# Four graph layers in one kernel: weighted values from PSUM on VectorE, the first norm's rstd applied late, a new order

## The chip, the cores and the metric

The kernel runs on the 8 cores of one Trainium2 chip, two graphs of 16 on each core, with no traffic between the cores. The metric is the device time of the slowest core in microseconds, as the median of several runs.

## The reference

Each graph has 512 nodes with 128 features and a 512x512 matrix `adj`. Four blocks follow one another, each with a norm over the features, a relu, a graph layer and a residual:

```
h = relu(layernorm(x))
x = x + L0(h, adj)      # attention: h@W, 4 heads of 32, e_dst[i] + e_src[j], leaky_relu,
                        # only where adj > 0.5, softmax over j, sum of weights * values
h = relu(layernorm(x));  x = x + L1(h, adj, adj)   # 7 relations: A@HW, A^T@HW, shifted, own; max over them; + b
h = relu(layernorm(x));  x = x + L2(h, adj)        # (A + I) normed by degrees, relu
h = relu(layernorm(x));  x = x + L3(h, adj)        # second norm with gamma and beta, Laplacian, softplus
```

In a row of the attention without an edge the softmax is uniform, so the mean of all values stands there.

## The kernel before, in words

Every core holds its two graphs (g = 0 and 1) in SBUF. The nodes lie in four tiles of 128 partitions (T = 4). "Half" h means tiles 0-1 or 2-3, and every norm is worked in halves. The order of each engine's work is written out by hand as a list of calls at the end of its block. Each engine works its list strictly in order and the engines meet at counting semaphores.

The first stage, which the change touches most, runs so for each graph:

- VectorE: statistics of x (L837, L844, L850). GpSimd raises var + eps to the power -0.5 (`deviation`, L357). VectorE then writes z0 = (x - mean) * rstd (`apply0`, L863).
- TensorE transposes z0 (L1236). ScalarE copies it out of PSUM with a relu and sums the columns on the way (L628). TensorE multiplies by the weights W and by the two score vectors (`project`, L1246) and, with the column sums, gives the mean of the values (L1249). Between these steps it runs six matmuls whose result nobody reads (`keep_busy`, L1231), after eight more at the start (`warm_up`, L1226).
- The weights that `project` needs are ready only after the small product `score_weights` (L1220), which waits for the transfer of `heads_sb`.
- VectorE copies the scores out (`scores`, L874) and finds the smallest (L878). TensorE spreads it (`top_rows`, L1258), VectorE reduces it (`top_score`, L883) and forms relative scores (`relative`, L889, L890), and ScalarE takes two exponentials of them, the high and the low weight (`weights`, L640, L641). ScalarE also copies the values out of PSUM to `hv` and the mean to `mean` (`projected`, L633, L635).
- The values times the high weights (`hi_values`) and times the low weights (`low_values`) are made from `hv`: for graph 0 on VectorE (L901) and GpSimd (L383), for graph 1 both on GpSimd (L404, L383). Each call treats all four tiles of two heads (q = 0 or 1).
- The fp32 products are kept as three bf16 parts. The first is a view of the product. `rest_of_values` subtracts it (L908 on VectorE for graph 0, L411 on GpSimd for graph 1) and `last_of_values` (L914) subtracts the second. TensorE runs every product with these parts three times.
- `edge_marks` (L869) turns adj into fp8 marks. ScalarE compares the scores for each head (`sides`, L657, four instructions for each head of each graph, into one of two buffers), after TensorE has spread them with four transposes (`dst_rows`, L1277). VectorE combines side and edge (`head`, L922).
- TensorE sums over the edges: `no_edges(g, q)` (L1293, 48 matmuls) and `head(g, h)` (L1305, 48 matmuls). VectorE forms numerators and denominators (L930 to L955), attention (L960) and x1 (L967). GpSimd makes the part for rows without edges and adds bias (L418, L423, L375).

The second stage needs h1 of graph 0 (`apply1`, L974), its transpose (L1330), two 512-wide products with the matrix (L1344 `product_ath`, L1337 `product_ah`), their copies by ScalarE (L683 to L691), the sums of rows and columns (L666, L674, spread by L1322), and for each of four blocks `relation` (L1361 to L1365). VectorE takes the maximum (L979). Three small bf16 rows `c_rows` are brought there through DRAM by SyncE after `edge_parts` on GpSimd (L390 to L396). The third and the fourth stage have linear products (L1380, L1403), products with the matrix (L1389, L1414), transposes (L1372, L1395) and the evaluation in five pieces.

SyncE's list of transfers: half of x of graph 0, x of graph 1, `edge_in`, adj transposed of graph 0, `last_sb`, adj transposed of graph 1, rows, adj of both graphs, weights, and the two trips through DRAM. ScalarE issues the other half of x and `heads_sb`.

Of the kernel before, what the change touches and what calls it, by code (L numbers as in the profile page):

```python
# [29 lines left out]
P = 128  # L30
# [44 lines left out]
def graph_kernel(nc, x, adj, adj_t, mask, rows, heads, w1_nodes, edges_in, b1, last_in, out):  # L75
    ctx = ExitStack()
    with ctx:
# [67 lines left out]
        h0_sum = each("h0_sum", [P, 1])  # L145
# [3 lines left out]
        mean = each("mean", [P, F])  # L149
# [6 lines left out]
        a2 = each("a2", [P, T, HEADS])  # L156
        val = each("val", [P, T, HEADS, VAL])
# [55 lines left out]
        def sums_of(g, q, a):  # L213

            return bank(g, B_HEADS[q][a])[:, 0:4 * VAL].rearrange("p (b h v) -> p b h v", b=2, h=2)

        def words(tile):
# [4 lines left out]
        B_HEADS = ((1, 2), (0, 3))  # L222
# [7 lines left out]
                     (bank(far, 1), bank(far, 2), bank(far, 0), bank(far, 3)))  # L230
# [28 lines left out]
        (xb_ok, h0t_ps, h0t_sb, proj_ps, hv_ok, sd_ok, low_s_ok, top_ps, top_ok, rel_ok, d_top_ok, d_low_ok,  # L259
# [3 lines left out]
                "xb_ok", "h0t_ps", "h0t_sb", "proj_ps", "hv_ok", "sd_ok", "low_s_ok", "top_ps", "top_ok",  # L263
                "rel_ok", "d_top_ok", "d_low_ok", "b_ok", "a2_ok", "low_val_ok", "lo_ok", "edges",
                "side_ok", "pos_ok", "pos_used", "low_ok", "num_ok", "empty_ok", "den_ok",
                "rden_ok", "att_ok", "xe_ok", "xf_ok", "x1_ok"))
        z0_ok = [sem(f"z0_ok{g}") for g in range(GRAPHS)]
# [72 lines left out]
        def _(pool):  # L340
# [10 lines left out]

            def deviation(n, g, h):
# [25 lines left out]
            def low_values(g, q):  # L378

                hs, cut = slice(2 * q, 2 * q + 2), slice(2 * q * HF, (2 * q + 2) * HF)  # L380
                pool.wait_ge(b_ok, nth(g))
                pool.wait_ge(hv_ok, nth(g))
                G.tensor_tensor(val[g][:, :, hs, GRP:GRP + HF], hv[g][:, :, cut].rearrange("p t (h f) -> p t h f", h=2),  # L383
                                val[g][:, :, hs, GRP + HF:VAL].broadcast_to([P, T, 2, HF]), ALU.mult).then_inc(low_val_ok, 1)

# [13 lines left out]
            def hi_values(g, q):  # L399

                hs, cut = slice(2 * q, 2 * q + 2), slice(2 * q * HF, (2 * q + 2) * HF)
                pool.wait_ge(b_ok, nth(g))
                pool.wait_ge(hv_ok, nth(g))
                G.tensor_tensor(val[g][:, :, hs, 0:HF], hv[g][:, :, cut].rearrange("p t (h f) -> p t h f", h=2),  # L404
# [1146 lines left out]
```

## Time and profile before

| | us |
|---|---|
| median of 3 runs | 103.74 (103.3 to 104.35) |
| profiled execution, its own time | 102.95 |
| its span on the slowest core (core 2) | 100.9 |
| spans of the eight cores | 97.5 to 100.9 |
| busy in core 2: TensorE, VectorE, GpSimd, ScalarE | 88.8, 78.8, 61.3, 50.8 |

The span goes from the first to the last instruction of a core. The execution's own time has 2.05 us more, which lies outside the instructions. Times in rows count from the start of the span; rows are of core 2 unless another core is named.

### The profile page before, as it was taken

Reading aid. Unit: us, or ns where it says so; the run is one execution under the profiler, and the core shown is the slowest. Engines: PE = TensorE matmul, PEld = TensorE weight load, DVE = VectorE, ACT = ScalarE, POOL = GpSimd, SP = SyncE. Lnnn points to the kernel's source line nnn. Section 1 sums busy time; section 2 is a strip of 40 time slices with the busy share of each in tenths; the row PEclk is TensorE's granted clock in tenths of the full one; section 3 lists DMA queues with packets and bytes.
Section 4 is the critical chain, followed back from the end, with each engine's and each line's share of the span. In section 5 each row is a group of like instructions: output and inputs, shape, how many; then the busy total and the mean of one; then the engine's idle time right before and its main releaser. Section 6 shows DMA issues by size and latency. Waiting matters only on the chain.

```text
span 100.9 us, 2634 instructions; the slowest of 8 cores (97.5 to 100.9 us)
## 1 busy us (share of the span) xinstructions
PE 88.8 (88%) x956; PEld 69.1 (68%) x956; DVE 78.8 (78%) x256; ACT 50.8 (50%) x128; POOL 61.3 (61%) x110
## 2 busy tenths in 40 slices
PE   2929999179999999999969999999999989999940
PEld 1214887079999999954346645566779979689940
DVE  0579298999989899996697990049999998994881
ACT  3103089929979999984192115200103314364990
POOL 4145505805997570789397989996950701989630
PEclk9997699995999999999999999999999999999999
DMA  1989979980200000000000000000000000000033
GB/s 37 180 280 280 332 220 373 340 306 28 104 6 12 4 8 0 6 3 0 0 0 0 0 0 0 6 0 3 0 0 0 0 6 0 0 0 0 0 104 104
DMA packets 2952, 6.92 MB, mean 69 GB/s; under 512 B 502, under 2 KB 1917, under 8 KB 2429
## 3 DMA queue, kind: packets, MB, share of 16 engines
q1 hardware_dynamic: 2653, 6.51, 20.2%
q10 hardware_dynamic: 288, 0.27, 1.3%
q8 instruction: 7, 0.11, 0.5%
q14 instruction: 4, 0.03, 0.1%
HBM read 6.24 MB, written 0.53 MB: 67 GB/s over the span
## 4 chain that ended last, share of the span: by engine, by line
PE 77%; DVE 8%; DMA 6%; ACT 4%; issue 2%; ACTq 0%; DVEq 0%
PE ps L1305 13%; PE ps L1389 7%; PE ps L1293 7%; PE ps L1337 7%; PE ps L1344 7%; DMA heads_sb<-in_heads 6%; PE ps L1414 5%; PE ps L1364 5%; PE ps L1361 4%; PE ps L1403 4%; PE ps L1362 3%; DVE rest L908 3%; PE ps L1246 2%; PE ps L1380 2%; PE ps L1277 2%
## 5 line engine op out<-in xcount | busy, mean ns | idle before, releaser
L357 POOL TENSOR_TENSOR rstd<-ve,half_neg 128x2 f32<-128x2 f32 x16 | 11.5, 729 | 15.5 <-DVE ve L850 15.4
L657 ACT ACTIVATE side<-ps,sd 128x512 fp8e4<-128x512 f32 x32 | 19.1, 710 | 2.3 <-DVE late L922 2.3
L979 DVE TENSOR_REDUCE hv<-ps 128x128 f32<-128x896 f32 x8 | 8.4, 1081 | 7.0 <-PE ps L1365 7.0
L1305 PE MATMUL ps<-val,late 128*128 128x66 bf16 x128 | 13.2, 196 | 0.0
L1305 PE MATMUL ps<-rest,late 128*128 128x66 bf16 x128 | 13.1, 197 | 0.0
L1305 PE MATMUL ps<-part_lo,late 128*128 128x66 bf16 x128 | 13.1, 196 | 0.0
L1305 PEld LDWEIGHTS ps<-val,late 128*128 128x128 fp8e4 x128 | 12.4, 99 | 0.0
L1305 PEld LDWEIGHTS ps<-rest,late 128*128 128x128 fp8e4 x128 | 12.3, 99 | 0.0
L1305 PEld LDWEIGHTS ps<-part_lo,late 128*128 128x128 fp8e4 x128 | 12.4, 99 | 0.0
L922 DVE SCALAR_TENSOR_TENSOR late<-side,edge 128x512 uint32<-128x512 uint32 x8 | 7.4, 929 | 0.1
L1293 PE MATMUL ps<-part_lo,edge 128*128 128x66 bf16 x64 | 7.4, 204 | 0.0
L1293 PE MATMUL ps<-rest,edge 128*128 128x66 bf16 x64 | 7.4, 206 | 0.0
L1293 PE MATMUL ps<-val,edge 128*128 128x66 bf16 x64 | 7.3, 204 | 0.0
L1414 PEld LDWEIGHTS ps<-rest,adj_tr 128*128 128x128 f32 x64 | 7.2, 192 | 0.1
L1414 PE MATMUL ps<-rest,adj_tr 128*128 128x128 f32 x64 | 7.3, 275 | 0.0
L1337 PE MATMUL ps<-adj_tr,h 128*128 128x512 f32 x16 | 7.3, 599 | 0.0
L702 ACT ACTIVATE val<-ps,scales 128x128 f32<-128x128 f32 x8 | 2.5, 366 | 9.5 <-PE ps L1389 9.5
L1344 PE MATMUL ps<-adj_in,h 128*128 128x512 f32 x16 | 7.2, 592 | 0.0
L1293 PEld LDWEIGHTS ps<-part_lo,edge 128*128 128x128 fp8e4 x64 | 6.6, 104 | 0.0
L1293 PEld LDWEIGHTS ps<-rest,edge 128*128 128x128 fp8e4 x64 | 6.6, 104 | 0.0
L1293 PEld LDWEIGHTS ps<-val,edge 128*128 128x128 fp8e4 x64 | 6.6, 104 | 0.0
L1389 PE MATMUL ps<-att,adj_tr 128*128 128x128 f32 x48 | 6.5, 275 | 0.0
(162 smaller groups left out, 257.0 us busy)
## 6 DMA issues: line engine op xcount, KB each, us to landing
adj_tr<-in_adj_t SPq DMA_DIRECT2D x2, 1024.0 KB, 10.2
adj_in<-in_adj SPq DMA_DIRECT2D x2, 1024.0 KB, 15.5
w_sb<-in_w_nodes SPq DMA_DIRECT2D x1, 448.0 KB, 16.9
out_y<-late SPq DMA_DIRECT2D x3, 128.0 KB, 1.8
x_in<-in_x SPq DMA_DIRECT2D x1, 256.0 KB, 5.9
b_sb<-in_b SPq DMA_DIRECT2D x1, 256.0 KB, 16.8
w_norm<-norm_dram SPq DMA_DIRECT2D x1, 256.0 KB, 4.2
last_sb<-in_last_in SPq DMA_DIRECT2D x1, 193.0 KB, 8.6
```

The lines of the kernel that those rows point to most:

```text
L357: G.tensor_tensor(rstd[n][g][:, cut], ve[n][g][:, cut], half_neg[:, cut], ALU.pow).then_inc(pow_ok[n], 1)
L657: last = A.activation(side[n % 2][:, t, :].rearrange("p (t n) -> p t n", t=T), scores, ACT.Sign, bias=sd[g][:, 0, h, t:t + 1], scale=-1.0, ...
L922: V.scalar_tensor_tensor(pos[g][h].rearrange("p t n -> p (t n)").bitcast(bits), words(side[side_no(g, h) % 2]), 1, words(edge[g]), ALU.log ...
L979: V.tensor_reduce(best[g][:, k, :], banks(g, B_REL[k], 2).rearrange("p a n -> p (a n)")[:, 0:RELS * F] .rearrange("p (r f) -> p f r", f=F) ...
L1293: mm(bank(g, B_HEADS[q][i // 2])[:, o:o + 2 * VAL].rearrange("p (h v) -> p h v", h=2)[:, :, GRP:VAL], edge[g][:, t, i * P:(i + 1) * P], pa ...
L1305: last = mm(bank(g, B_HEADS[q][i // 2])[:, o:o + VAL], pos[g][h][:, t, i * P:(i + 1) * P], parts[g][n][:, t, h, :], start=False, stop=(i % ...
L1337: last = mm(bank(g, B_AH), h1[g][:, t, :], adj_tr[g][:, t, :], start=(t == 0), stop=(t == T - 1))
L1344: last = mm(bank(g, B_ATH), h1[g][:, t, :], adj_in[g][:, t, :], start=(t == 0), stop=(t == T - 1))
L1361: mm(a[:, 0:2 * F], aht[g][:, blk], w1_sb[:, 0:2, :], start=True, stop=False, skip_group_check=True)
L1364: mm(b, h1t[g][:, blk], w1_sb[:, 4:7, :], start=True, stop=False, skip_group_check=True)
L1389: last = mm(bank(g, B_CONV + h)[:, i * F:(i + 1) * F], left, y2[g][:, t, :], start=(t == 0), stop=(t == T - 1))
L1414: last = mm(bank(g, b)[:, i * F:(i + 1) * F], adj_tr[g][:, t, i * P:(i + 1) * P], u3[g][:, t, :], start=(t == 0), stop=(t == T - 1))
```

## The change

- `apply0` becomes `center0`: z0 = max(x - mean, 0) with no rstd, so it waits for the statistics alone. The order of VectorE's first calls is new (both halves' statistics, then both centerings, then the variances).
- The rstd of the first norm, always positive, is applied later: `scores` multiplies the raw scores by it while it copies them, and a new small instruction `scaled_weights` makes `wr` = weights * rstd.
- `hi_values` and `low_values` are all on VectorE and read the projection straight from PSUM, times `wr`. The copy `hv` on ScalarE (L633) is gone. They, `rest_of_values` and `last_of_values` go by halves of the nodes with all four heads, where they went by pairs of heads with all tiles. `no_edges` is split the same way into two calls of 24 matmuls.
- ScalarE's copy of the transposed z0 loses its column sum. The sums come from TensorE: `column_sums_of_h0` multiplies z0 by the column rstd (eight products one column wide, for both graphs), `mean_rows` spreads them. Both stand in the middle of the attention's matmuls.
- All six `keep_busy` matmuls are gone. `h0_transposed(0, 0)` stands ahead of `score_weights`.
- The paddings (memsets of c_rows, shift_c, sum_cols) go from VectorE to GpSimd, between its second and third `deviation`.
- Graph 1's attention sums use the banks in the other order. Every engine's list is in a new order: `own_blocks(0)` on GpSimd comes right after the four first deviations, `edge_parts(2)` and `(3)` later, `degree_sums(1)` ahead of `deviation(1, 1, *)`; TensorE takes `h1_transposed` after the two products with the matrix; in the fourth stage the transposes and `laplace_linear` of graph 0 stand between the products of graph 1, and `laplace_product(0)` comes before the last `laplace_linear`s. SyncE's list is as it was.

The core of the diff:

```
-            def apply0(g, h):
-                dve.wait_ge(pow_ok[0], nth(2 * g + h))
+            def center0(g, h):
+                dve.wait_ge(mv_ok[0], nth(2 * g + h))
...
-                V.tensor_copy(sd[g][:]..., proj[:, :, :, F:COLS]).then_inc(sd_ok, 1)
+                V.tensor_tensor(sd[g][:]..., proj[:, :, :, F:COLS], rstd[0][g]..., ALU.mult).then_inc(sd_ok, 1)
...
+            def scaled_weights(g):
+                dve.wait_ge(b_ok, nth(g))
+                V.tensor_tensor(wr[g][:], val[g]...[:, :, :, :, HF], rstd[0][g]..., ALU.mult).then_inc(wr_ok, 1)
+            def hi_values(g, a):
+                dve.wait_ge(wr_ok, nth(g))
+                V.tensor_tensor(val[g][:, cut_of(a), :, 0:HF], projected(g, a),
+                                wr[g][:, cut_of(a), :, 0:1]..., ALU.mult).then_inc(hi_val_ok[g], 1)
...
+            def column_sums_of_h0():
+                pe.wait_ge(hi_val_ok[far], 2)
+                pe.wait_ge(low_val_ok, nth(far, 2, 2))
+                pe.wait_ge(pow_ok[0], GRAPHS * HALVES)
+                for g in range(GRAPHS):
+                    for t in range(T):
+                        last = mm(mean_ps[:, o:o + 1], z0[g][:, t, :], rstd[0][g][:, t:t + 1], ...)
...
-            def no_edges(g, q):
+            def no_edges(g, q, a):
                 pe.wait_ge(edges, nth(g))
-                pe.wait_ge(lo_ok, nth(g, q + 1, 2))
+                pe.wait_ge(lo_ok, nth(g, a + 1, 2))
```

VectorE's new list from the first scores to the first heads: scores(0), aggregate, low_scores(0), center0(1, 0), center0(1, 1), top_score(0), variance, relative(0), edge_sums, variance, low_relative(0), scaled_weights(0), edge_marks(0), hi_values(0, 0), low_values(0, 0), scores(1), rest_of_values(0, 0), low_scores(1), hi_values(0, 1), low_values(0, 1), last_of_values(0, 0), rest_of_values(0, 1), norm_rows, last_of_values(0, 1), head(0, 0).

## Rows read from the trace of the kernel before

**Rows 1.** Spans of the cores and mean granted TensorE clock.
```profile
core 2: 100.9 us, clock 0.966
...
core 6: 97.8 us, clock 1.000
```

**Rows 2.** Chain that ended last, core 2, to the first heads: start, us, what.
```profile
1.16 6.09 DMA heads_sb<-in_heads
...
10.08 2.10 PE ps L1246 x8
...
12.44 0.21 DVE sd L874
...
17.31 2.98 DVE rest L908
...
21.90 2.35 PE ps L1293 x48
24.25 2.18 PE ps L1305 x48
```

**Rows 3.** Stretches of core 2: share of engines, then granted clock, DMA share, GB/s.
```profile
9.00:10.00 1.00, 1.00 (x4) 0.15 (x1) 0.93 (x6) 0.69 (x2) 0.76 (x2) 0.50 0.96 240
...
18.00:20.00 2.00, 0.06 (x1) 0.00 (x0) 2.00 (x1) 2.00 (x4) 1.72 (x3) 1.00 1.05 346
...
24.00:25.00 1.00, 1.00 (x23) 1.00 (x21) 0.97 (x2) 1.00 (x3) 1.00 (x2) 0.50 0.00 0
```

**Rows 4.** Timeline of GpSimd in core 2.
```profile
18.47 1.25 POOL L375 TENSOR_TENSOR xb<-x_in,rows_sb 128x512 f32<-128x512 f32 x1
```

**Rows 5.** Timeline of VectorE in core 6.
```profile
15.69 1.38 DVE L908 TENSOR_TENSOR rest<-val 128x528 f32<-128x528 f32 x1
```

**Rows 6.** Chain that ended last in core 6.
```profile
9.37 1.19 PE ps L1246 x8
...
18.68 1.57 PE ps L1293 x48
```

**Rows 7.** Timeline of VectorE in core 2.
```profile
13.58 1.20 DVE L869 TENSOR_SCALAR edge<-adj_tr 128x2048 fp8e4<-128x2048 f32 x1
...
20.63 0.69 DVE L914 TENSOR_TENSOR part_lo<-rest 128x528 bf16<-128x528 f32 x1
...
23.34 0.70 DVE L908 TENSOR_TENSOR rest<-val 128x528 f32<-128x528 f32 x1
...
26.05 2.08 DVE L869 TENSOR_SCALAR edge<-adj_tr 128x2048 fp8e4<-128x2048 f32 x1
...
41.41 1.09 DVE L974 TENSOR_SCALAR h<-h,rstd 128x128 f32<-128x128 f32 x4
```

**Rows 8.** Groups of instructions, core 2: busy us, mean ns, idle before.
```profile
L429 POOL TENSOR_TENSOR adj_own<-adj_tr,ident 128x128 f32<-128x128 f32 x8 | 3.4, 454 | 0.0
...
L1389 PE MATMUL ps<-att,adj_own 128*128 128x128 f32 x16 | 3.2, 281 | 0.5 <-DVE att L994 0.5
...
L863 DVE TENSOR_SCALAR z<-x_in,mv,rstd 128x128 f32<-128x128 f32 x8 | 2.4, 340 | 0.3 <-POOL rstd L357 0.3
...
L930 DVE TENSOR_TENSOR low<-ps,a 128x132 f32<-128x132 f32 x8 | 2.0, 288 | 0.5 <-PE ps L1305 0.5
...
L901 DVE TENSOR_TENSOR val<-hv,val 128x256 f32<-128x256 f32 x2 | 1.2, 640 | 0.1
```

**Rows 9.** Chain of core 2 from the last head on.
```profile
42.89 0.47 PE ps L1330 x4
...
50.55 0.59 ACT aht L687
51.14 0.35 issue
...
75.55 1.79 PE ps L1389 x16
...
80.77 0.62 DVE att L994 x2
...
86.39 0.38 ACT h1t L709
```

More of the change, by code:

```diff
@@ L148, in graph_kernel @@
         hv = each("hv", [P, T, F])
-        mean = each("mean", [P, F])
+        mean = sb("mean", [P, GRAPHS, F])
         sd = each("sd", [P, 2, HEADS, T])
@@ L753, in _ @@
             sides(1, 0, 1)
+            column_sums_of_h0()
             sides(1, 1, 0)
             sides(1, 1, 1)
+            mean_rows()
             sides(1, 2, 0)
             sides(1, 2, 1)
+            low_weights(1)
             sides(1, 3, 0)
@@ L807, in _ @@
             V = nc.vector
-            def constants():
-                V.memset(c_rows[:], 0.0)
-                V.memset(shift_c[:], SHIFT)
-                for g in range(GRAPHS):
-                    V.memset(sum_cols[g][:, :, SUM_ROWS + PARTS:P], 0.0)
-                    last = V.memset(sum_cols[g][:, :, SUM_ROWS:SUM_ROWS + PARTS], 1.0)
-                last.then_inc(s_const, 1)
             def norm_rows():
@@ L1072, in _ @@
-            rest_of_values(0, 1)
-            last_of_values(0, 1)
+            edge_marks(1)
             head(0, 2)
-            edge_marks(1)
+            scaled_weights(1)
+            hi_values(1, 0)
+            hi_values(1, 1)
+            low_values(1, 0)
             low_sums(0, 0)
+            numerators(0, 0)
+            low_values(1, 1)
+            low_relative(1)
             head(0, 3)
-            numerators(0, 0)
             head(1, 0)
+            last_of_values(1, 0)
+            last_of_values(1, 1)
@@ L1226, in warm_up @@
                     mm(bank(1, 3), ident_b[:], ident_b[:].unsqueeze(1).broadcast_to([P, T, P]), start=True, stop=True)
-            def keep_busy(many):
-                for _ in range(many):
-                    mm(bank(1, B_PROJ + 1), ident_b[:], ident_b[:].unsqueeze(1).broadcast_to([P, T, P]), start=True, stop=True)
             def h0_transposed(g, h):
@@ L1248, in project, with column_sums_of_h0, mean_rows @@
                 last.then_inc(proj_ps, 1)
-                mm(bank(g, B_PROJ + 1)[:, 2 * COLS:2 * COLS + F], h0_sum[g][:, 0:1].broadcast_to([P, P]), w0c[:, 0:F],
-                   start=True, stop=True).then_inc(proj_ps, 1)
+            def column_sums_of_h0():
+                pe.wait_ge(hi_val_ok[far], 2)
+                pe.wait_ge(low_val_ok, nth(far, 2, 2))
+                pe.wait_ge(pow_ok[0], GRAPHS * HALVES)
+                for g in range(GRAPHS):
+                    o = GRAPHS * F + g
+                    for t in range(T):
+                        last = mm(mean_ps[:, o:o + 1], z0[g][:, t, :], rstd[0][g][:, t:t + 1], start=(t == 0), stop=(t == T - 1))
+                last.then_inc(h0_sum_ps, 1)
+            def mean_rows():
+                pe.wait_ge(h0_sum_sb, 1)
+                for g in range(GRAPHS):
+                    last = mm(mean_ps[:, g * F:(g + 1) * F], h0_sum[:, g:g + 1].broadcast_to([P, P]), w0c[:, 0:F],
+                              start=True, stop=True)
+                last.then_inc(mean_row_ps, 1)
             def top_rows(g):
@@ L1456, in _ @@
             product_ah(0)
+            h1_transposed(0)
+            sums_across(1)
             relation(0, 0)
```

384 lines of the change are left out of this document (193 added, 191 removed).

## The prediction

> **What bounds the kernel now.** I read the cores' spans first, then the chain of work that ended last, then the stretches with their clock, and at last the timelines around the places that these pointed to. The spans differ by more than 3 us between cores that do the same work: core 2 has 100.9 us at a mean clock of 0.966, core 6 has 97.8 us at 1.000 [rows 1]. The time is that of the slowest core, so the question is what core 2 has lost. In its chain, TensorE runs nearly without a break from the attention's first matmuls at 21.90 to 95.3 us, and only a few waits under 1 us stand in between. What comes before 21.90 is a chain of steps that wait for one another: the transfer of heads_sb to 7.25, the projection at 10.08, the scores at 12.44, and one VectorE instruction, L908, of 2.98 us [rows 2]. So there are two stages with different limits: a front of latency, up to about 24 us, and TensorE's own work from there.
>
> Two things in the front are special. L908 takes 0.70 us where nothing disturbs it [rows 7]. Of the 2.98 us, 2.3 are a wait: it ends at 20.29, 0.57 us after GpSimd has finished a run of instructions that ends with L375 at 19.72 [rows 4]. In core 6 the same instruction takes 1.38 us [rows 5]. And during that wait TensorE has next to nothing to do (0.06 us of the stretch 18 to 20); its clock is then at half, 1.2 instead of 2.4 GHz, in the stretch 24 to 25 [rows 3]. It was at half also in the stretch 9 to 10, behind the wait for heads_sb, which is why core 2's projection takes 2.10 us and core 6's 1.19 [rows 2, 6].
>
> **The change, part by part.** I work core 2 through.
>
> 1. Up to the scores. The centering no longer waits for rstd, so half of it is transposed before heads_sb lands. After 7.25 there remain score_weights (0.4), one pair of transposes (0.2), the 0.6 us copy and 0.1 of hand-overs: the projection starts at 8.6, not 10.08. It takes 1.19 at the full clock [rows 6], not 2.10, and the mean's product behind it (0.24) is gone. The scores start at 9.85, not 12.44. Their product with rstd needs GpSimd's powers, done about 2 us before. If the clock is at half here too, 0.9 is lost (a rival, below).
>
> 2. From the scores to the last part of the values. In the trace this is 12.44 to 21.25 (L914 starts at 20.63 and frees TensorE 0.62 later) [rows 2, 7], 8.8 us with the stall of 2.3, so 6.5 without. The new list has to reach both halves before the second `no_edges` call. It adds two more centerings (0.5 by the pace in which L863 comes, 0.24 to 0.34 [rows 8]), six tiny instructions (0.7), one more `rest` and one more `last` (0.6 each). hi and low for graph 0 are four reads of PSUM with 256 elements. L930 reads 132 elements from PSUM in 288 ns, and its pace is lower still [rows 8]; with 256, from 0.3 to 0.55; I take 0.35, so 1.4 in place of L901's two, 1.2. Sum: 6.5 + 0.5 + 0.7 + 1.2 + 0.2 = 9.1.
>
> 3. GpSimd beside it. It loses low_values, and the paddings are now off VectorE, where they were in idle time anyway: no gain, no loss. But `own_blocks(0)`, four instructions of 454 ns [rows 8], now falls on edge_marks(0) and rest_of_values(0, 0). edge_marks took 1.20 alone and 2.08 while GpSimd worked [rows 7]. Bounds: nothing, up to all four blocks, 1.8, and as much again for a second victim if they trade places, less what the PSUM reads cover; 0 to 2.7. I take 0.9 (that pair of rows) and 0.4 for the rest instruction: 1.3.
>
> So the last part is ready at 9.85 + 9.1 + 1.3 = 20.25. The first half of no_edges has run before that, the second half takes 0.8: the first head starts at 21.05 instead of 24.25 [rows 2]. The front gives 3.2 us. TensorE's longest idle time there is near 1.3 us (between the first transposes and heads_sb), shorter than the stretches that preceded either fall of the clock, so I count no half clock.
>
> What this trace shows of the stall is a wait until GpSimd is done; the reads of PSUM (L930) kept their duration beside a busy GpSimd. The Trainium skill ("SBUF — State Buffer", who interferes with whom) has it that a VectorE instruction with two SBUF inputs contends with a GpSimd one that reads SBUF, one with at most one such input outside the two-port modes does not, and whichever starts first goes first. The trace agrees (2.98 against 0.70, L930 unmoved). By that rule alone edge_marks(0), ahead of own_blocks by some 0.4 us, would lose nothing, and the sum would be 0.9 us lower than mine.
>
> 4. The attention on TensorE. From the first head to the end of the last: 24.25 to 42.89, 18.6 us [rows 2, 9]. Of that 0.6 was half clock (2.18 where 48 such matmuls take 1.57 [rows 2, 6]). The new list has inside it a fourth dst_rows (0.45), which was ahead of it, mean_rows (two products, 0.5) and column_sums_of_h0: eight fp32 products of one column, 16 passes with their weight loads. The trace has none so narrow. A pass with 128 columns comes each 0.112 us (16 in 1.79 [rows 9]), a bf16 pair with its load each 0.033 [rows 6]: 0.5 to 1.8. As the fp32 load is the likelier limit I take 1.4. Sum 18.0 + 0.45 + 0.5 + 1.4 = 20.4, to 41.45. That is 1.4 us earlier than before.
> Beside it VectorE has four more values instructions for graph 1 (1.4), two scaled_weights (0.3) and 0.2 more in hi; GpSimd loses six products. h1 of graph 0 was ready at 42.5 [rows 7], 0.4 us ahead of TensorE. It hangs on head(0, 3), which stands 0.5 us further from the end now; the cover stays, if thin.
>
> 5. relation(0, 0) now waits for the copy of h1's transpose, not that of aht; the 0.59 and 0.35 us [rows 9] in which TensorE stood still are partly filled by h1_transposed and sums_across(1), while one more copy is waited for. Between -0.5 and +0.4; I take 0.1 gained. c_rows arrives 2 to 3 us before it is wanted though edge_parts(2) and (3) are later.
>
> 6. Third and fourth stage. TensorE's waits for y2 (0.62) and for the copy glt (0.38) [rows 9] are now filled by graph 0's transposes and laplace_linear. With hand-overs 1.05 at most, nothing at least (then laplace_product(0) waits for u3); residual2(0, 1) stands ahead of conv_in(1, *), so not all is won: 0.8. The end behind the last matmul is the same.
>
> Sum: 1.4 + 0.1 + 0.8 = 2.3 us on core 2, to 98.6. Core 6, with no stall and no half clock, hardly moves (its front gain is spent on own_blocks and the narrow products), so the cores come together near 98. The execution's own 102.95 becomes 100.65; against the median of the runs (103.74, 0.77% above that execution) this is 101.4.
>
> **The rivals.**
> - A. The half clock comes in the front, as the keep_busy matmuls are gone. For: TensorE's work before 9 us is sparse, and one such fall is in the trace [rows 3]. Against: the longest gap is shorter. Price 0.9 in the projection and 0.3 around it: 102.6.
> - B. The lock stall comes back: VectorE waits for all four own_blocks, and TensorE idles 2 us again with a half clock after it. Stall 1.4 more than I took, clock 0.7 (part of 2.35 - 1.57): 103.5, no change. For: 2.98 was such a wait, for three instructions in a row [rows 2, 4]. Against: the PSUM reads don't wait.
> - C. VectorE becomes the bound of the attention, and the kernel is slower. It carries 1.9 us more there, and if it has to give GpSimd the lock as often as before, nothing of the front's gain arrives: h1 of graph 0, at 42.5 now [rows 7], would come at 42.5 + 1.9 + 1.3 = 45.7, and TensorE, which had its last head at 42.89, would start the next stage 2.8 later; less the 0.9 of steps 5 and 6, 1.9 slower: 104.85 against the execution's 102.95, 105.6 against the median. It decides as soon as h1 is later than the last head. Against: GpSimd's work in that stretch shrinks by six products of some 0.6 us.
> - D. No lock at all and narrow products at 0.5: 2.2 less than my sum, 99.2.
>
> **How the numbers follow.** Forecast (98.9 to 102.5) 0.60, A 0.12, B 0.13, C 0.08, D 0.07. A measurement of this kernel can tell about 1% from no change. Faster by more than that is under 102.7: nearly all of the forecast, D, and half of A, 0.72. Within 1%: B, the other half of A, the forecast's edge, 0.20. Slower: C, 0.08. The range leaves out C and the end of B: 99.2 to 103.4.
>
> **What would show it.** L908's first instruction at 0.7, at most 1.4 us, in all cores; the projection at 8 to 9 us; the first head near 21 us; spans within 1.5 us of each other; clock 1.00 from 5 us on; column_sums between 0.5 and 1.8; TensorE idle before L1403 gone. Wrong if the first head starts after 23, if TensorE waits for h1 of graph 0, or if edge_marks(0) takes 3 us.

## The result, and the profile after

The changed kernel takes 104.98 us (median of 19 runs, 103.58 to 109.16) where the kernel before takes 103.74 (19 runs, 102.38 to 104.95). The ratio is 1.0118, 95% interval 1.007 to 1.0165: slower by 1.2%, where 2.3% faster was forecast. A ratio compares only executions in the chip's faster state, while a time is the median of all, so a ratio need not be the quotient of two times. The profiled execution of the changed kernel took 103.75, with spans of 98.8 to 101.5 us. These are lines of the view of the cores:

```profile
core 1: 98.8 us, clock 0.991
core 2: 101.5 us, clock 1.000
...
core 4: 100.5 us, clock 0.976
core 5: 100.7 us, clock 0.963
```

Five cores are now above 100.6, and core 2 is the slowest again, as in [rows 1]. From the timelines of TensorE in every core comes this table (us; "block" is from the start of the first head to the end of the last; "stop" is the longest time in the block in which TensorE stands still):

| core | first head, block, last head: before | projection | first head | block | last head | stop |
|---|---|---|---|---|---|---|
| 0 | 20.1, 19.0, 39.2 | 2.18 | 22.1 | 21.1 | 43.2 | none |
| 1 | 22.4, 18.5, 40.9 | 1.19 | 17.6 | 23.3 | 40.9 | 2.3 |
| 2 | 24.1, 18.8, 42.9 | 2.18 | 22.5 | 21.1 | 43.6 | none |
| 3 | 24.0, 18.1, 42.1 | 2.18 | 20.5 | 22.6 | 43.1 | 1.6 |
| 4 | 20.7, 19.4, 40.1 | 1.19 | 18.2 | 24.6 | 42.8 | 2.1 |
| 5 | 23.2, 18.1, 41.3 | 2.18 | 20.9 | 22.0 | 42.9 | 1.0 |
| 6 | 20.1, 19.6, 39.7 | 1.19 | 17.8 | 23.3 | 41.2 | 2.3 |
| 7 | 22.2, 18.1, 40.3 | 2.18 | 21.9 | 21.2 | 43.1 | none |

Three things stand in it. Cores 1, 4 and 6 begin their heads at 17.6 to 18.2, about three microseconds earlier than forecast, and have nothing of it at the last head, which is no earlier than before. The other five have a projection of 2.18 us and begin late. And no block is shorter than 21.1, where 18.1 to 18.8 was usual without a stop. The longest block, 24.6 in core 4, has a half clock (1.2 instead of 2.4 GHz) behind its stop as well: the granted clock of its stretch 24.0 to 27.4 is 0.50.

The first loss, in the timeline of TensorE (start, us, what). Core 2, then core 1:

```profile
8.93 2.18 PE L1248 MATMUL ps<-heads_sb,h0t 128*128 128x136 f32 x8 [0.68 <-ACT h0t L623]
11.62 1.12 PE L1275 MATMUL ps<-ident,low_s 128*128 128x128 f32 x4 [0.51 <-DVE low_s L868]
```
```profile
6.87 1.19 PE L1248 MATMUL ps<-heads_sb,h0t 128*128 128x136 f32 x8 [0.68 <-ACT h0t L623]
8.57 0.65 PE L1275 MATMUL ps<-ident,low_s 128*128 128x128 f32 x4 [0.51 <-DVE low_s L868]
```

The same eight products take nearly twice as long (1.8 times). The wait ahead of them is the same. In core 0 the stretches (length, then busy time and count of PE, PEld, DVE, ACT, POOL, then granted clock) give the level: 0.50 of full speed, 1.2 GHz.

```profile
8.00:9.00 1.00, 0.66 (x4) 0.42 (x4) 1.00 (x7) 0.54 (x3) 1.00 (x4) 1.00 0.94 262
...
10.00:12.00 2.00, 1.51 (x7) 1.19 (x6) 0.45 (x5) 0.00 (x0) 0.00 (x0) 0.50 1.04 358
12.00:14.00 2.00, 1.98 (x8) 1.23 (x9) 1.57 (x8) 0.00 (x0) 0.00 (x0) 0.50 0.83 216
```

Cores 2 and 3 show a clock of 1.00 in this stretch and yet have the same long durations, so the row of the clock alone would hide it.

The second loss, in core 1: its waits on TensorE, and the stretches on both sides of the longest one.

```profile
PE ps L1315 <- issue: 2.3, 1, 2.3
```
```profile
0.00:21.30 21.30, 16.98 (x214) 12.25 (x214) 16.18 (x60) 11.68 (x25) 8.15 (x22) 1.00 0.88 272
21.30:23.50 2.20, 0.00 (x0) 0.00 (x0) 2.17 (x8) 2.20 (x5) 1.45 (x2) 1.00 0.27 88
```

TensorE has run 214 products with their weight loads, then none for 2.3 us, and it waits for nothing that the profile shows ("issue"). The stop is at product 214 in cores 1, 3, 4, 5 and 6. In the first microsecond of core 1's stop the queues of the DMA engines (packets, MB, share) hold this:

```profile
q1 hardware_dynamic: 121, 0.14, 40.5%
q8 instruction: 1, 0.02, 5.7%
```

The one packet of queue 8 carries 16384 bytes of instructions. It ends at 22.27, TensorE goes on at 23.56. In all five cores the stop ends 1.3 to 1.5 us after that packet.

The third loss is the block itself. The narrow products take 1.7 us, 0.105 for each of 16 (engine, operation, count: shortest, median, longest in ns, first and last start), core 2:

```profile
L1259 PEld LDWEIGHTS ps<-rstd,z x16: 186/192/192, 28.2 to 29.9; 128*128 128x128 f32 x16
L1259 PE MATMUL ps<-rstd,z x16: 242/250/250, 28.2 to 29.9; 128*128 128x1 f32 x16
```

What the change was to do on VectorE it did. Timeline of VectorE, core 2, against [rows 7]:

```profile
14.69 1.21 DVE L856 TENSOR_SCALAR edge<-adj_tr 128x2048 fp8e4<-128x2048 f32 x1
15.82 0.40 DVE L895 TENSOR_TENSOR val<-ps,wr 128x256 f32<-128x256 f32 x1
16.16 0.40 DVE L901 TENSOR_TENSOR val<-ps,wr 128x256 f32<-128x256 f32 x1
17.95 0.22 DVE L862 TENSOR_TENSOR sd<-ps,rstd 128x32 f32<-128x32 f32 x1 [1.40 <-PE ps L1248]
18.06 0.70 DVE L908 TENSOR_TENSOR rest<-val 128x528 f32<-128x528 f32 x1
```

L908 is down from 2.98 to 0.70, and the reads of PSUM come each 0.34 us. But a new wait stands ahead of it: L862 is `scores(1)`, in VectorE's list ahead of rest_of_values(0, 0), and it waits 1.40 us for graph 1's projection on TensorE. In the five cores with the long projection this wait is 0.5 to 1.4 us, in the three others there is none. By this way the slower TensorE also delays VectorE and the last part of the values.

### The profile page after: what moved, and what is told of

The parts are those of the page before. It is cut to its first block, busy times and chain, and to the rows that moved or that the text cites. A ratio compares the mean times of both kernels' runs of the same rounds, so it can differ in the third digit from the quotient of the medians.

```text
span 100.8 us, 2649 instructions; the slowest of 8 cores (98.8 to 101.5 us)
## 1 busy us (share of the span) xinstructions
PE 90.0 (89%) x966; PEld 70.2 (70%) x966; DVE 75.5 (75%) x258; ACT 49.7 (49%) x124; POOL 58.3 (58%) x110
## 3 DMA queue, kind: packets, MB, share of 16 engines
q1 hardware_dynamic: 2653, 6.51, 21.9%
## 4 chain that ended last, share of the span: by engine, by line
PE 51%; ACT 14%; DVE 13%; POOL 7%; DMA 7%; issue 5%; ACTq 0%; POOLq 0%; DVEq 0%
DMA heads_sb<-in_heads 7%; PE ps L1327 6%; PE ps L1436 6%; ACT side L653 5%; PE ps L1386 4%; PE ps L1297 4%; PE ps L1315 4%; PE ps L1359 3%; PE ps L1366 3%; DVE stat L825 3%; PE ps L1383 3%; PE ps L1384 3%; ACT junk L662 3%; ACT junk L670 2%; PE ps L1248 2%
## 5 line engine op out<-in xcount | busy, mean ns | idle before, releaser
L373 POOL TENSOR_TENSOR rstd<-ve,half_neg 128x2 f32<-128x2 f32 x16 | 12.7, 796 | 19.6 <-DVE ve L838 19.4
L653 ACT ACTIVATE side<-ps,sd 128x512 fp8e4<-128x512 f32 x32 | 19.1, 703 | 1.2 <-DVE late L922 1.0
L1327 PE MATMUL ps<-val,late 128*128 128x66 bf16 x128 | 12.4, 192 | 0.0
L1327 PE MATMUL ps<-rest,late 128*128 128x66 bf16 x128 | 12.4, 193 | 0.0
L1327 PE MATMUL ps<-part_lo,late 128*128 128x66 bf16 x128 | 12.4, 193 | 0.0
L1327 PEld LDWEIGHTS ps<-part_lo,late 128*128 128x128 fp8e4 x128 | 11.9, 96 | 0.0
L922 DVE SCALAR_TENSOR_TENSOR late<-side,edge 128x512 uint32<-128x512 uint32 x8 | 7.8, 971 | 0.3 <-ACT side L653 0.2
L687 ACT COPY atht<-ps 128x512 f32<-128x512 f32 x2 | 1.2, 582 | 12.9 <-PE ps L1366 12.9
L1315 PE MATMUL ps<-val,edge 128*128 128x66 bf16 x64 | 6.8, 196 | 0.2 <-issue 0.2
L411 POOL TENSOR_TENSOR rest<-val 128x528 f32<-128x528 f32 x2 | 2.6, 1291 | 7.5 <-DVE val L901 7.5
L1315 PE MATMUL ps<-rest,edge 128*128 128x66 bf16 x64 | 6.8, 197 | 0.0
L1315 PE MATMUL ps<-part_lo,edge 128*128 128x66 bf16 x64 | 6.8, 195 | 0.0
```

The lines of the kernel that those rows point to most:

```text
L653: last = A.activation(side[n % 2][:, t, :].rearrange("p (t n) -> p t n", t=T), scores, ACT.Sign, bias=sd[g][:, 0, h, t:t + 1], scale=-1.0, ...
L922: V.scalar_tensor_tensor(pos[g][h].rearrange("p t n -> p (t n)").bitcast(bits), words(side[side_no(g, h) % 2]), 1, words(edge[g]), ALU.log ...
L1315: mm(bank(g, B_HEADS[g][q][i // 2])[:, o:o + 2 * VAL].rearrange("p (h v) -> p h v", h=2)[:, :, GRP:VAL], edge[g][:, t, i * P:(i + 1) * P], ...
L1327: last = mm(bank(g, B_HEADS[g][q][i // 2])[:, o:o + VAL], pos[g][h][:, t, i * P:(i + 1) * P], parts[g][n][:, t, h, :], start=False, stop=( ...
```

## The experiments

The runs come in four groups. Every ratio is against the kernel before, run beside its group on the same chip, with its 95% interval. Other groups ran on other chips, so ratios and not times are compared across them.

### First group: the front, the sums, the late order

**Busy front.** The kernel after, with six products whose result nobody reads:

```
             h0_transposed(0, 0)
+            keep_busy(4)
             score_weights()
             h0_transposed(0, 1)
+            keep_busy(2)
             project(0)
```

> The changed kernel, with six idle matmuls in the front again: four behind the first pair of transposes, two ahead of the first projection. Theory 'half clock in the front': the projection takes 1.2 us in every core and no core's front is at half clock; the first head comes 1.5 to 2.5 us earlier in the cores where it was slow. The time falls only as far as what gates the next stage allows: if TensorE gates it, by 1.5 to 2 us; if GpSimd's sums of degrees gate it (rival), by under 1 us. Theory 'the clock does not matter': no change.

Measured: 107.25, ratio 1.0385 (1.0327 to 1.0443). All eight projections take 1.19, and the first head comes at 18.5 to 19.4 in every core: 1.2 to 3.4 us earlier in the five cores that had the long projection, 0.7 to 1.4 us later in the three others. The clock is as expected, the time is not: the kernel is slower. Every core has a stop in head(0, 1), at product 215, of 1.6 to 3.1 us. In core 4 half the clock follows on it for 10 us:

```profile
0.00:22.00 22.00, 17.97 (x215) 12.46 (x215) 15.66 (x58) 11.10 (x24) 8.16 (x22) 1.00 0.87 267
22.00:24.90 2.90, 0.00 (x0) 0.00 (x0) 1.14 (x4) 1.84 (x4) 1.58 (x2) 1.00 0.41 119
26.40:36.00 9.60, 9.60 (x102) 9.54 (x100) 3.58 (x8) 4.37 (x9) 1.69 (x2) 0.50 0.01 2
```

So filling cures the half clock of the front, but a faster front alone only reaches the stop sooner.

**Sums late.** `sums_across(1)` on TensorE moved from ahead of relation(0, 0) to behind product_ath(1), as the chain of the changed kernel led there through GpSimd.

> The changed kernel, with sums_across(1) on TensorE behind product_ath(1) instead of ahead of relation(0, 0). Theory 'relation(0, 0) waits for GpSimd's degree_sums(1)': the first relation starts 0.8 to 1.2 us earlier after the last head in every core, 0.8 to 1.2 us faster. Rival 'TensorE gates that stage by its own work': the first relation starts at most 0.3 us earlier and the time stays within 0.3 us.

Measured: 104.41, ratio 1.0087 (1.0046 to 1.0129). From the last head to relation(0, 0) it is 8.64 to 8.67 us, against 8.64 to 8.76 before the edit. What the chain named was not what sets relation(0, 0), and this idea fell.

**Short sums.** Only one of the four node tiles goes into the column sums, so the mean for rows without edges is made of a quarter of the nodes.

```
-                    for t in range(T):
+                    for t in range(1):
```

> The changed kernel, which sums the columns of h0 over the first of four tiles only: 4 narrow passes in place of 16. Left out are three quarters of the column sums, so the mean for rows without edges is another. If the 1.85 us of these passes in the attention are a full loss: 1.3 us faster. If VectorE, ScalarE's sides or GpSimd's sums gate the end of the attention: under 0.5 us.

Measured: 102.98, ratio 0.9937 (0.9868 to 1.0005). The block without a stop falls from 21.1 to 19.8, and the ratio is 1.8% under the changed kernel's 1.0118. So the narrow products are a loss of the expected size in the block. Behind the block part of it is lost again: in the six cores whose block is under 20.4, relation(0, 0) comes 9.1 to 9.7 us after the last head instead of 8.7, as TensorE now waits up to 0.9 us for h1 of graph 0 from VectorE.

**Busy front and sums late together** gave 108.05, ratio 1.0219 (1.0075 to 1.0364), far from the gain that its expectation named.

> The first two edits together. If GpSimd's sums gate the relation and hid the gain of a faster front: both edits together give more than the sum of them, 2 to 3 us, and the time is under that of the kernel before. If each loss is by itself, the sum of the two.

The trace agrees with the first run's: first heads at 18.7 to 19.7, stops of 1.4 to 3.6 us at product 215 in all cores.

### Second group: is the stop the instruction packet?

If the packet has to wait for the input transfers, a later issue of those must move it. SyncE's loads of adj_in, w_sb, b_sb and mask_sb go behind the norm rows; the first of them is then issued at 17.7 to 22.8 us, by core (edit in short):

```
-            load_adj(0) ... mask_sb
             spread_norm_rows()
+            load_adj(0) ... mask_sb
```

> The changed kernel, with both adj_in loads and those of w_sb, b_sb and mask_sb issued behind the norm row's way through DRAM (about 19 us instead of 4 to 8 us); nothing else moves, and the first reader of these tiles starts at 37.8 us. Theory (TensorE's instructions are fetched by a 16384-byte packet of queue 8 that stands behind the input transfers; TensorE stands still at its matmul 214 until some 1.4 us after that packet is in): the packet starts before 18 us instead of 21.3 to 23.5, and the gap of 1.6 to 2.3 us at matmul 214 is gone in every core. The cores whose first head starts at 17.6 to 18.2 then have a block of about 21.1 us instead of 23.3 to 24.6 and end their heads near 39; the cores with a front at half clock had a gap of a microsecond or none, still end near 42.5 to 43.5, and set the time: ratio 1.00 to 1.012 against the kernel before. Rival (the gap is TensorE's own, or a wait that the profile does not show, and has nothing to do with the transfers): the gap stays at matmul 214 with 1.6 to 2.3 us, whenever the packet comes.

Measured: 105.57, ratio 1.024 (1.0169 to 1.0312). In core 3, whose front goes like core 6 of the kernel after (no_edges at 15.3 and 15.5), the packet starts at 17.72 instead of 21.34, and the block is 21.1 with no stop; the blocks of cores 1, 5 and 7 are the same. The queues of core 3 in the stretch 17.6 to 18.7:

```profile
q1 hardware_dynamic: 18, 0.04, 21.0%
q8 instruction: 1, 0.02, 5.3%
```

In the cores that issue the moved loads late, the packet is no earlier (it starts at 24.44 in core 0), and stops up to 0.7 us remain. So the early cores are as the theory said and the late ones are not; the ratio is above the expected 1.00 to 1.012. That the loads beside the attention of the slow cores are what costs this is the likely cause, not shown by itself.

**The kernel before with the same edit:**

> The kernel before with the same loads issued late. Theory: its gaps of 0.6 to 1.1 us inside head(0, 1) in cores 0, 4 and 6 go, but those are the fast cores; the cores with a half clock in front of their first head reach that instruction after the packet is in, so the time stays within 1% (0.99 to 1.003). Rival (the input transfers also slow the front itself, through the front's own loads): the first head comes earlier in all cores and the time falls by more than 1%.

105.2, ratio 1.0212 (1.0155 to 1.0269). Its stops at product 215 are gone, and all eight cores now stop at product 341 for 0.7 to 2.3 us; the blocks are 19.4 to 22.1 instead of 18.1 to 19.6. The expectation of no change missed: the stop had moved by one packet, and to where the slow cores meet it too.

**Busy front and late loads:**

> The changed kernel with TensorE kept busy in its front (as in the first experiment: four and two more products of the kernel before) and the loads late. Theory: the projections are all at full clock, the first head starts at 18.5 to 19.4 us in every core, and without the gap the block takes 21.1 us: last head at 39.7 to 40.6 in every core instead of 41.7 to 47.7, no half clock in the attention; ratio 0.96 to 0.985 against the kernel before, where the same kernel with early loads had 1.0385. Rival (TensorE falls to half clock in the attention for another reason than the gap, such as its load): cores with last heads above 43 remain and the ratio stays over 1.01.

102.81, ratio 0.9937 (0.9891 to 0.9983), against 1.0385 with early loads, and still short of the expected 0.96 to 0.985. The stop at 215 is gone but for one of 0.35 us, and there is a new one, in seven of eight cores, at product 340, of 0.9 to 2.1 us. Core 2:

```profile
0.00:29.15 29.15, 25.36 (x340) 19.29 (x340) 22.75 (x71) 17.21 (x35) 12.67 (x26) 1.00 0.64 171
29.15:31.10 1.95, 0.00 (x0) 0.00 (x0) 1.35 (x3) 0.54 (x1) 0.00 (x0) 1.00 0.96 339
32.00:35.00 3.00, 3.00 (x59) 3.00 (x57) 0.29 (x2) 2.80 (x6) 1.72 (x3) 0.50 0.29 101
```

In the kernel after with late loads the two stops lie at 214 and 340: between them are 126 products and 126 weight loads, 252 instructions and what few there are besides. The second packet lies at 28.90 to 29.82, in the midst of the moved loads, and TensorE goes on at 31.19, 1.4 us after its end:

```profile
q1 hardware_dynamic: 50, 0.41, 106.8%
q8 instruction: 1, 0.02, 5.5%
```

This settles what the stop is: TensorE halts at fixed counts, one packet of instructions apart, and goes on 1.2 to 1.6 us after that packet is in. All 83 such stops of over 0.3 us in the traces, at 214 or 215, 339 to 341, 465 or 468 and 592, agree. And it moves from one packet to the next when the loads move. The Trainium skill ("Runtime: NRT & Kernel Launch", Instruction fetch mechanics) describes such a refill in blocks of 16 KiB, 256 instructions, and calls the cost of a boundary mostly hidden. The trace agrees on the size (16384 bytes, 252 instructions counted), and not on the cost beside heavy transfers: 0.3 to 3.6 us over the runs.

**Early sums.** The late loads, and the narrow products ahead of norm_rows, where TensorE waits; they write beside the norm rows, and VectorE copies both (the main lines of the edit).

```
             project(1)
+            column_sums_of_h0()      # into sum_ps = bank(far, B_TOP)[:, 2 * F:2 * F + GRAPHS]
             norm_rows()
...
             dst_rows(1, 1)
-            column_sums_of_h0()
...
+                V.tensor_copy(h0_sum[:], sum_ps)
                 V.tensor_copy(norm_sb[:], norm_ps).then_inc(s_norm_sb, 1)
```

> The changed kernel with the loads late and its 16 narrow products for the column sums of h0 taken out of the attention block and put in front of norm_rows, where TensorE waits (0.6 us ahead of dst_rows(0, 2), 0.5 us ahead of the first no_edges); their sums go to columns of the norm rows' bank, and VectorE copies them beside the norm rows. Theory (the block is bounded by TensorE, and the column sums are 1.7 of its 21.1 us): the block takes 19.3 to 19.6 us, the first head comes up to 0.7 us later, last head 1.0 to 1.7 us earlier than with late loads alone; ratio 0.985 to 1.0. If the front stays at half clock in some cores, the first head there is at 20.5 to 22.5 us still. Rival (another engine bounds the block once the sums are out): the block stays above 20.5 us in the cores without half clock.

104.2, ratio 1.0117 (1.0058 to 1.0175), against 1.024 without the early sums and an expected 0.985 to 1.0. The block is 19.6 to 19.9 in the three cores with stops of 0.4 us at most. The others have stops of 1.3 to 1.9 us at product 339, and three of them 0.6 to 1.4 us more at 465.

### Third group: the loads in paced pieces

Now nearly every piece is issued only when an earlier one has landed, so that little stands ahead of a packet at any time (in short; `w_sb` and `b_sb, mask_sb` stand for their loads):

```
+            sync.wait_ge(s_rows_in, 16)
+            load_adj(0, 0)                  # tiles 0-1 of graph 0
+            sync.wait_ge(s_adj[0], 16)
+            load_adj(0, 1)
             spread_norm_rows()
+            load_adj(1, 0)
+            sync.wait_ge(s_adj[1], 16)
+            load_adj(1, 1)
+            sync.wait_ge(s_adj[1], 32)
             w_sb
+            sync.wait_ge(s_w1, 16)
             b_sb, mask_sb
```

**With the busy front and the early sums:**

> The changed kernel with TensorE kept busy in its front, the column sums in front of norm_rows, and the loads of adj_in, w_sb and b_sb in pieces of 256 to 512 KB, each issued when the one before has landed (from about 14 us on), so that no more than one piece stands ahead of an instruction packet. Theory (the front at half clock, the stop at an instruction packet behind the bulk, and the 1.7 us of narrow products are the three that ate the gain): no gap over 0.3 us at matmuls 214, 340 or 465, first head at 19.0 to 20.0 us in all cores, block 19.3 to 20.0, last head 38.5 to 39.8, relation up to 1 us later behind it than the usual 8.6; ratio 0.945 to 0.97 against the kernel before. Rival (late loads only moved the gap, and any transfer beside the attention makes one): a gap of 1 us or more remains in most cores, ratio over 0.98.

100.33, ratio 0.9701 (0.9637 to 0.9765): faster than both kernels. Here are spans of an execution of 101.69 us, core 0 to core 4, and core 2's stretches before and during the block:

```profile
core 0: 97.7 us, clock 1.000
core 1: 99.9 us, clock 0.999
core 2: 97.7 us, clock 1.000
core 3: 97.9 us, clock 1.000
core 4: 97.9 us, clock 0.998
```
```profile
0.00:19.25 19.25, 16.55 (x136) 11.57 (x137) 12.79 (x53) 8.05 (x17) 8.15 (x22) 1.00 0.67 193
19.25:38.80 19.55, 19.21 (x554) 19.04 (x550) 19.03 (x54) 19.30 (x43) 8.69 (x11) 1.00 0.43 133
```

The first head comes at 19.1 to 19.5 in seven cores (21.4 in core 1, where heads_sb landed later), the block is 19.6 to 19.7 in seven. One stop at a packet is left, of 0.55 us, in core 0. In core 2 TensorE is busy for 19.2 of 19.55 us. Of the 1.5 us by which the block is shorter, about 1 is lost right behind it: relation(0, 0) comes 9.7 us after the last head, since TensorE waits for h1 of graph 0 from VectorE. The page has this wait for the slowest core, 1; core 2's is 1.00 us too:

```profile
L1373 PE MATMUL ps<-adj_in,h 128*128 128x512 f32 x16 | 7.3, 599 | 1.0 <-DVE h L979 1.0
```

**Paced loads alone:**

> The changed kernel with the paced loads alone. Theory: gaps gone, block 21.1 us in every core without half clock in it, but the cores whose front ran at half clock still start at 20.5 to 22.5 us and end their heads at 42 to 43.7, and they set the time: ratio 0.995 to 1.012. Rival (the gap was the larger cost): ratio under 0.99.

104.0, ratio 1.0149 (1.0027 to 1.0272). Seven blocks are 21.1 and there is no stop at a packet; in the eighth, core 7, TensorE runs at half clock for 3.4 us right behind the narrow products. But five projections are at 2.17 or 2.18 us, and last heads come as late as 43.9. So with the stops gone and the half clock left nothing is gained: the front is a bound of its own.

**The kernel before with paced loads:**

> The kernel before with the same paced loads. Theory: its gaps (0.6 to 1.1 us in three cores) were not in the slowest cores, so it gains little: ratio 0.985 to 1.0; in the run with all loads late at once it lost 2%, and that loss must be gone when the loads are paced. Rival (the loss of 2% came from the later loads themselves): ratio 1.01 to 1.03.

103.29, ratio 1.0006 (0.9957 to 1.0055). The loss of the late loads is gone, and no gain is made.

**Busy front and paced loads, sums in the block:**

> The changed kernel with the busy front and the paced loads, column sums where the change has them. Theory: first head 18.5 to 19.4 us, block 21.1 in every core, last head 39.7 to 40.5: ratio 0.96 to 0.98, that is 1 to 1.5 us above the kernel of this call that also moves the column sums. Rival (narrow products cost nothing once the stops are gone): the two are equal.

102.19, ratio 0.9889 (0.9827 to 0.995). It missed its 0.96 to 0.98: the first head is at 18.2 to 19.5 and seven blocks are 21.1 to 21.4, as expected, but that gives less time than I had worked out, and in core 0 a stop of 1.2 us at product 215 is left. Pacing makes the stops rarer, it does not exclude them. Against the kernel before with the same loads (1.0006) this is what the change is worth nearly without its two side effects: 1.2%. The early sums are worth another 1.9%.

### Fourth group: where the half clock and the stall come from

**The kernel before without its six keep_busy products:**

> The kernel before without its six keep_busy products, nothing else changed. Theory (they, and not the old order, kept the front at full clock): the first projection takes 2.18 us instead of 1.19 in at least four of eight cores, the transposes and edge rows around it at half clock too, first head about 2 us later there; ratio 1.01 to 1.03. Rival (the old order of the front is what kept the clock): projection 1.19 in all cores but one or two, as before; ratio 0.995 to 1.005.

103.39, ratio 1.0078 (1.0027 to 1.013). The projection takes 2.18 in six cores, 1.61 in one, 1.19 in one. Core 6, timeline and stretches:

```profile
8.94 2.18 PE L1246 MATMUL ps<-heads_sb,h0t 128*128 128x136 f32 x8 [0.78 <-ACT h0t L628]
```
```profile
9.00:11.00 2.00, 2.00 (x9) 2.00 (x10) 1.62 (x8) 0.00 (x0) 1.00 (x2) 0.50 0.92 278
11.00:13.00 2.00, 2.00 (x9) 1.35 (x9) 1.07 (x5) 0.77 (x2) 1.30 (x3) 0.50 0.97 325
```

So it is their removal and not the new order; with them only core 2 had the doubled duration, and core 3 a part of it. The time rises by less than the expected 1 to 3%. One reason stands in the traces: the slowest core of the kernel before, 2, had the long projection already, so the latest first head moves only from 24.1 to 25.5.

**The kernel before without the stall at L908**, with two of GpSimd's calls moved (in short):

```
-            edge_parts(1)
-            add_bias(0)
             hi_values(1, 0), low_values(1, 0), rest_of_values(1, 0)
+            edge_parts(1)
...
             rest_of_values(1, 1)
+            add_bias(0)
```

> The kernel before with edge_parts(1) behind rest_of_values(1, 0) and add_bias(0) behind rest_of_values(1, 1), so that GpSimd's run beside L908 ends 1.6 us earlier; nothing else changed. Both theories expect L908's first instruction at 0.7 to 1.5 us instead of 2.98 in the slow cores, and the first no_edges 1.3 to 1.6 us earlier there. Theory A (a faster front arrives at matmul 215 ahead of its instructions): a stop at matmul 215 appears in most cores, 0.5 to 1.5 us long, and takes more than half of it back; ratio 0.99 to 1.0. Theory B (the stop is no matter in the kernel before, the gain arrives): ratio 0.98 to 0.988, and stops at matmul 215 in at most three cores, as before.

103.56, ratio 1.0186 (1.012 to 1.0251), where both theories had at most 1.0. The medians of all executions, 103.56 and 102.99, lie only 0.6% apart, so the size of the loss is uncertain; a gain there is not. L908 is down to 1.38 in all cores, first heads come at 19.2 to 22.1 (before: 20.1 to 24.1), and no core has a half clock before or in its block. Yet every block is 20.2 to 20.3. Six cores stop at product 215 for 0.5 to 1.6 us, as theory A said. The rest neither theory had: the stall is merely somewhere else. In core 0, which has no stop at a packet, it looks so. Timelines of VectorE and of GpSimd:

```profile
29.71 2.64 DVE L946 TENSOR_SCALAR empty<-num 128x8 f32<-128x8 f32 x1
32.26 0.69 DVE L914 TENSOR_TENSOR part_lo<-rest 128x528 bf16<-128x528 f32 x1
```
```profile
30.03 1.06 POOL L411 TENSOR_TENSOR rest<-val 128x528 f32<-128x528 f32 x1
31.05 1.25 POOL L375 TENSOR_TENSOR xb<-x_in,rows_sb 128x512 f32<-128x512 f32 x1
```

An instruction on eight elements for each partition, 0.16 us in the kernel before, lasts until add_bias is done, and TensorE stands still for 1.65 us until the L914 behind it has ended. Cores 5 and 7 show the same (2.64 and 2.63); in the other five it is L922 that lasts 2.75 to 2.77 us beside the same two instructions, and 1.10 later. add_bias took its stall along. The Trainium skill ("SBUF — State Buffer", Who interferes with whom) counts tensor_scalar among the instructions that can take the port shared with GpSimd, which one engine then holds for a whole instruction while the other is blocked. The trace agrees that such an instruction can be held up by GpSimd; here the wait (2.64 us) spans two of GpSimd's instructions, L411 and L375.

**The fastest version with two filling products fewer:**

> The version that beat both (busy front, paced loads, early column sums; ratio 0.970) without the two filling products ahead of project(0); the four behind h0_transposed(0, 0) stay. Theory: these two only cover the 0.6 us wait for the copy of z0's transpose; projection at 1.19 us in at least seven cores, first head up to 0.3 us earlier, ratio 0.965 to 0.975. Rival (every microsecond of filling counts): projections of 2.18 us in some cores and a ratio over 0.985.

100.13, ratio 0.9777 (0.9637 to 0.9917), an interval that holds the 0.9701 of the version itself. All projections take 1.19, so the two are not needed for the clock.

**The fastest version with sums_across(0) ahead of product_ath(0):**

> The same version with sums_across(0) ahead of product_ath(0), so that four small transposes stand in TensorE's wait of 1.0 us for h1 of graph 0. Theory: relation(0, 0) comes 0.2 to 0.45 us earlier behind the last head (9.3 to 9.5 instead of 9.73 us), ratio 0.965 to 0.97, hardly to be told from the version itself. Rival (another wait, ScalarE's copies, sets relation(0, 0)): 9.73 as before.

103.98, ratio 1.0163 (1.0076 to 1.0249), where the version itself has 0.9701. Both theories missed. The sums' last part is ready on GpSimd only 1.2 to 2.8 us after the last head, TensorE stands still until then, and in three cores (0, 1 and 5) it runs at half clock for 3.4 us behind that. relation(0, 0) comes 9.9 to 13.0 us after the last head, not 9.7. Core 0:

```profile
42.23 0.61 PE L1351 MATMUL ps<-ident_b,sum_cols 128*128 128x128 bf16 x4 [2.83 <-POOL sum_cols L459]
```
```profile
42.30:45.50 3.20, 3.20 (x8) 1.65 (x9) 1.33 (x2) 3.04 (x10) 3.12 (x4) 0.52 0.03 7
```

## Why the prediction was wrong, step by step

Two steps failed. The first is the last clause of step 3's sum, "so I count no half clock": five of eight cores ran their projection in 2.18 us instead of 1.19, and it cost core 2, the slowest, 2.9 us up to its first head. The second is a term that step 4 put at nothing without a reason, TensorE's wait for its own instructions: 1.0 to 2.3 us in five cores. Taking out either alone gains nothing (ratios 1.0385 with the half clock gone, 1.0149 with the stops gone); with both mostly out the change is 1.1% faster, and with the narrow products, sized too small, moved as well, 3.0%.

1. Up to the scores. The start was near (8.93 in core 2, 8.6 forecast), the duration was not: 2.18 instead of 1.19 in five cores. Rival A named it, at 1.2 us and a chance of 0.12. From the start of the projection to the first head the full-clock cores take 10.73 us, the others 12.75 to 13.61: it costs 2.0 to 2.9 us, since the transposes, edge rows and the second projection are slow with it, and VectorE waits for that projection (L862, 1.40 us in core 2). The rival's price was too low by a factor of two. Of my argument the premise held in core 2 (the longest idle time ahead of the projection was 1.18 us) and the conclusion did not. Four of the five cores with the long projection have a wait of 1.0 to 2.0 us for heads_sb, the three others have none; yet the kernel before has such waits of 1.0 to 1.9 us in five cores and, with its six filling products, keeps the projection at 1.19 in four of them. Without the six it has the long projection in six cores.
2. and 3. Up to the values. Right in kind, too dear in size. At full clock the list cost 10.73 us from the projection on where I had 12.45. The contention of own_blocks, put at 1.3, was nearly nothing: edge_marks took 1.20 to 1.22, as alone [rows 7], and the rest instruction 0.70 to 0.94. The Trainium skill ("SBUF — State Buffer", Who interferes with whom) has the instruction that issues first go first, and the prediction had weighed a sum by that rule; the trace agrees: where edge_marks ran into own_blocks, in core 1, it was GpSimd's four instructions that took longer, 2.64 us instead of 1.69. The reads of PSUM came each 0.34 us, against 0.35 taken. That this step was 1.7 us too dear hid more than half of the 2.9 us of the half clock: the first head of core 2 missed by only 1.5 us through luck.
4. The attention. I had 20.4; it is 21.1 without a stop. The narrow products took 1.78 from their start to the next product, instead of 1.4; the fourth dst_rows and mean_rows took what I had given them (0.46, 0.52). In five cores a stop of 1.0 to 2.3 us comes on top, which no rival held. The gap of 1.07 us in head(0, 1) was in the trace of core 6 before, as "issue"; I did not weigh it, since that core was not the slowest. It was the sign that a faster front can arrive ahead of TensorE's instructions.
5. relation(0, 0): 0.1 gained forecast, none measured (8.6 to 8.8 us from the last head, 8.6 before).
6. The late stages: 0.8 forecast, 0.37 measured (45.6 to 45.23 us from relation(0, 0) to the end of the last product with the Laplacian).

For core 2 the sum of these is its own miss: forecast 98.6, measured 101.5. First head 1.5 later, block 0.7 longer, what follows 0.75 more (0.15 gained instead of 0.9). "The cores come together" holds for six of them, but at 100.5 to 101.5 and not at 98; cores 1 and 6 are at 98.8 and 98.9, so the spans lie 2.7 us apart. Rival B did not come: L908 is at 0.70 in core 2. D had the lock right and the narrow products wrong. C (VectorE bounds the attention) was the one on the slower side, and it was not what made the changed kernel slower; in core 2 TensorE is busy for nearly all of the attention:

```profile
21.00:43.00 22.00, 21.96 (x583) 21.45 (x580) 20.69 (x59) 20.15 (x45) 9.23 (x12) 1.00 0.11 34
```

But C stands right behind the other causes. VectorE is busy for 20.69 of these 22.00 us, and as soon as the block is 1.5 us shorter, TensorE waits 1.0 us for h1 of graph 0, which was one of the signs named for C. For the kernel before, the fourth group shows that an earlier first head was no gain as long as the packet and the moved stall stood behind it; what it gives with the stall gone altogether was not run.

Open is why the packet starts at 21.3 us in one core and 23.5 in another, and so by which way the loads delay it. Of the block's 21.1 us the parts named add up to 20.9; the rest is also TensorE's own time, as it never stands still there.

## What to carry to other kernels

Fill a front that waits, or leave the filler in when the order changes: the price is not only the product behind the wait (1.0 us here) but all until the clock is back (2.0 to 2.9 us). Bulk loads that are wanted late are better issued in pieces that wait for one another than all at once beside a long unrolled list, early or late; look for "issue" waits at the same count of products in every core. A GpSimd instruction that stalls a VectorE one takes the stall along when it is moved, so it needs a place where VectorE has nothing urgent to do. And when a bound is taken away, look which wait stands right behind it.

## What was not expected of the hardware

- TensorE stops at fixed counts (214 or 215, then 339 to 341 products) until 1.2 to 1.6 us after a 16384-byte packet of instructions has landed; the packet started 3.6 us earlier (17.72 in core 3 of the late loads, 21.34 in core 6 of the changed kernel) when 2.7 MB of loads were issued later.
- A core whose clock row says 1.00 ran eight products in 2.18 us instead of 1.19.
- With the busy front alone, TensorE ran at 1.2 GHz for about 10 us behind a stop of 3.0 us in core 4, while busy all the time, and for 3.4 us behind one of 3.1 us in core 5; behind the stops of 1.6 to 2.3 us in the six others no such fall came, while core 4 of the changed kernel had one of 3.4 us behind a stop of 2.1 us.
- A product one column wide with its 128-column fp32 weights comes each 0.105 us (16 in 1.68), near the 0.112 of one with 128 columns [rows 9].
